# Moving the norms and the time steps of a state-space stage into its scan block, and a feed-forward norm into its stage by halves

## What was changed

In `q4_ffn` the norm's block is gone: the weights' block does the norm itself, in two halves of 4 tiles, and interleaves it with the first weights; TensorE turns the first half, does one product of it, turns the second half, and goes on. The down projection begins with the banks of tokens 4 to 7 and waits for `hh_lo` by rows, not for all of it. In `mamba` the small load, the norm and the time steps move into the scan block. The second norm's factor is computed from the variance (`var * (1 + EPS) + EPS * EPS`), so the rows are scaled once, `norm_w` is applied by ScalarE and VectorE as they read the turned rows out of PSUM, and x + xn is formed by ScalarE from per-row factors. The buffers of the time steps are parts of the scan's own tiles. The running sums are stored to DRAM and loaded back within the block.

```diff
-        with ExitStack() as pre:
-            xn = pre.enter_context(nc.sbuf_tensor(name + "xn", [P, NT, D], F32))
-            norm_transpose(nc, g, name + "n_", hT, xn)
...
+                statistics(0)
+                statistics(1)
+                normalise(0)
+                e.wait_ge(sh_in, 16)
+                dequantize(0)
+                low_rows(0)
+                dequantize(1)
+                normalise(1)
+                low_rows(1)
+                dequantize(2)
+                dequantize(3)
...
+                turn(0)
+                e.wait_ge(hT_lo, HALF_T)
+                product(0, 0, 0)
+                turn(1)
+                product(0, 1, 0)
+                e.wait_ge(hT_lo, NT)
+                product(0, 0, 1)
+                product(0, 1, 1)
+                for f in range(1, FT):
...
-                e.wait_ge(hh_lo, 2 * FT)
+                            product(f, m, h)
...
+
+                    for t in (4, 5, 6, 7, 0, 1, 2, 3) if f == 0 else range(NT):
+                        if f == 0 and t in (4, 0):
+                            e.wait_ge(hf_ready, 2 * FT - 2 if t else 2 * FT)
...
-        with ExitStack() as pre:
-            xn = pre.enter_context(nc.sbuf_tensor(name + "xn", [P, NT, D], F32))
-            norm_transpose(nc, g, name + "n_", hT, xn, rms_w=nw)
-        with ExitStack() as pre:
-            time_steps(nc, g, Chip(nc, pre, name + "t_"), hT, ts, td, a_dram, e_dram)
...
-        names = ("const_in", "cw_in", "full", "w_hi", "w_lo", "tapped", "active", "hc_ready", "hcw_ready", "sub_d",
+
+        HALF_T = NT // 2
+        NTC = TOK // HALF
+        xr = z[:, 2:4].rearrange("p a b n -> p (a b) n")
+        zz, az, ez, w1 = (z[:, 4 + n].rearrange("p b n -> p (b n)") for n in range(4))
+        dt, acs, E, dec = zz, ez, az, w1
+        dw = gate[:, 0, 0, :]
...
                 e.dma_start(dgn[:], d["dgn"].rearrange("g p a k -> p g a k")).then_inc(s["const_in"], 16)
+                for k in range(4, 8):
+                    load(k)
+                e.wait_ge(s["acs_ready"], NTC)
+                e.dma_start(a_dram, acs).then_inc(s["stored"], 16)
+                e.wait_ge(s["e_ready"], 1)
+                e.dma_start(e_dram, E).then_inc(s["stored"], 16)
+                e.wait_ge(s["stored"], 32)
+                load_sums(0)
+                load_sums(1)
...
+                def time_step(h):
+                    e.wait_ge(s["hT_lo"], DT * (h + 1))
...
+                turn_rows(0)
+                turn_rows(1)
+                e.wait_ge(s["dw_lo"], 1)
+                time_step(0)
+                time_step(1)
                 for item in (("B", 0), ("C", 0), ("h", 0), ("h", 1), ("g", 0)):
                     project(item, 0)
                     project(item, 1)
+                    if item == ("C", 0):
+                        turn_steps()
+                    if item == ("h", 0):
+                        turn_rest()
...
+                def residual(h):
+                    for t in range(h * HALF_T, (h + 1) * HALF_T):
+                        e.activation(x[:, t, :], x[:, t, :], ACT.Identity, scale=ra[:, t:t + 1], bias=rb[:, t:t + 1]
+                                     ).then_inc(s["resid"], 1)
...
+                split(1)
+                high_rows(0)
+                high_rows(1)
+                split(2)
+                split(3)
+                e.wait_ge(s["affine"], 2)
+                e.wait_ge(s["xr_ready"], NT)
+                residual(0)
+                e.wait_ge(s["zz_ready"], SEQS)
+                e.activation(az, zz, ACT.Abs).then_inc(s["az_ready"], 1)
+                e.wait_ge(s["az_ready"], 1)
+                e.activation(ez, az, ACT.Exp, scale=-1.0).then_inc(s["ez_ready"], 1)
+                e.wait_ge(s["w1_ready"], 1)
+                e.activation(az, w1, ACT.Ln).then_inc(s["ln_ready"], 1)
                 e.wait_ge(s["cw_in"], 16)
-                for item in (("B", 0), ("C", 0), ("h", 0), ("h", 1)):
+                newest_tap("B", 0)
+                residual(1)
+                newest_tap("C", 0)
+                e.wait_ge(s["acs_ready"], NTC)
+                e.activation(E, acs, ACT.Exp).then_inc(s["e_ready"], 1)
+                e.wait_ge(s["dif"], 1)
...
+                    e.tensor_scalar(ve[:, 1, cut], mv[:, cut, 1], 1.0 + EPS, EPS * EPS, ALU.mult, ALU.add
+                                    ).then_inc(s["var_ready"], 1)
...
+                def normalise(h):
+                    e.wait_ge(s["rs_ready"], h + 1)
+                    if h:
+                        e.wait_ge(s["turned"], HALF_T)
+                    for t in range(h * HALF_T, (h + 1) * HALF_T):
+                        e.tensor_scalar(xr[:, t % HALF_T, :], x[:, t, :], mv[:, t, 0:1], rs[:, 1, t:t + 1],
+                                        ALU.subtract, ALU.mult).then_inc(s["xr_ready"], 1)
...
+                statistics(0)
+                statistics(1)
+                normalise(0)
+                e.wait_ge(s["dw_hi"], 1)
+                e.tensor_tensor(dws.lo, dw, dws.hi_read, ALU.subtract).then_inc(s["dw_lo"], 1)
+                e.wait_ge(s["nw_in"], 32)
+                low_rows(0)
+                normalise(1)
+                low_rows(1)
+                e.tensor_scalar(ra[:], rs[:, 0, :], 1.0, None, ALU.add).then_inc(s["affine"], 1)
+                e.scalar_tensor_tensor(rb[:], mv[:, :, 0], -1.0, rs[:, 0, :], ALU.mult, ALU.mult
+                                       ).then_inc(s["affine"], 1)
+                e.wait_ge(s["a_ready"], 1)
+                ch.link(e.tensor_scalar(nA[:], nA[:], -1.0, None, ALU.mult))
+                for h in range(SEQS):
+                    e.wait_ge(s["dt_mm"], h + 1)
+                    e.tensor_scalar(zz[:, h * SEQ:(h + 1) * SEQ], ps[4 + h], hp[:, 0:1], None, ALU.add
+                                    ).then_inc(s["zz_ready"], 1)
...
                 e.wait_ge(s["cw_in"], 16)
+                convolve("B", 0)
+                convolve("C", 0)
+                for n in range(4):
+                    e.wait_ge(s["ts_turned"], n + 1)
+                    src = ps[(6, 7, 4, 5)[n]].rearrange("p (t h) -> p t h", t=4)
+                    e.tensor_copy(ts[:, 4 * (n % 2):4 * (n % 2) + 4, n // 2, :], src).then_inc(s["ts_copied"], 1)
+                e.wait_ge(s["ts_copied"], 4)
                 differences(0)
-                for item in (("B", 0), ("C", 0), ("h", 0), ("h", 1)):
+                e.wait_ge(s["ts_turned"], 5)
+                e.tensor_copy(td[:], ps[6].rearrange("p (t h) -> p t h", t=4)).then_inc(s["ts_copied"], 1)
+                for item in (("h", 0), ("h", 1)):
                     convolve(*item)
                 differences(2)
...
-def time_steps(nc, g, c_, hT, ts, td, a_dram, e_dram):
```

More of the change, by code:

```diff
@@ L268, in arrived, with half, turned @@
             return 16 * sum(loads(v) for v in range(u % 2, u + 1, 2))
+        def half(h):
+            return slice(h * HALF_T, (h + 1) * HALF_T)
+        def turned(t):
+            return 4 + t % 4
         def view(t, u):
@@ L301, in _, with statistics, low_rows @@
             def _(e):
-                e.wait_ge(sh_in, 16)
+                ch = Chain(e, dve)
                 done = [0]
+                def statistics(h):
+                    for t in range(h * HALF_T, (h + 1) * HALF_T):
+                        ch.step(e.bn_stats(st[:, t, :], x[:, t, :]))
+                    ch.wait()
+                    for t in range(h * HALF_T, (h + 1) * HALF_T):
+                        ch.step(e.bn_aggr(mv[:, t, :], st[:, t, :]))
+                    ch.wait()
+                    e.tensor_scalar(ve[:, half(h)], mv[:, half(h), 1], EPS, None, ALU.add).then_inc(var_ready, 1)
+                def normalise(h):
+                    e.wait_ge(rstd_ready, h + 1)
+                    if h:
+                        e.wait_ge(t_done, HALF_T)
+                    for t in range(h * HALF_T, (h + 1) * HALF_T):
+                        e.tensor_scalar(xn[:, t % HALF_T, :], x[:, t, :], mv[:, t, 0:1], rstd[:, t:t + 1],
+                                        ALU.subtract, ALU.mult).then_inc(xn_ready, 1)
+                def low_rows(h):
+                    for t in range(h * HALF_T, (h + 1) * HALF_T):
+                        sl = (slice(None), slice(None), slice(t * P, (t + 1) * P))
+                        e.wait_ge(hT_hi, t + 1)
+                        e.tensor_tensor(hT.lo[sl], ps[turned(t)].rearrange("p (a n) -> p a n", a=DT),
+                                        hT.hi_read[sl], ALU.subtract).then_inc(hT_lo, 1)
                 def dequantize(u):
@@ L347, in _ @@
             def _(e):
+                for h in range(2):
+                    e.wait_ge(var_ready, h + 1)
+                    e.tensor_tensor(rstd[:, half(h)], ve[:, half(h)], nhalf[:, 0:HALF_T], ALU.pow
+                                    ).then_inc(rstd_ready, 1)
                 for u in range(NW):
@@ L360, in split, with high_rows @@
```

(183 more changed lines are left out.)

118 lines of the change are left out of this document (11 added, 107 removed).

## The program it belongs to

```python
# feed-forward: 4-bit weights W1, W3, W2 are unpacked and scaled
h = jax.nn.silu(x @ W1.T) * (x @ W3.T)
return h @ W2.T
# state-space: in the stage, x is the layer norm xn of the running rows
residual = x
h = x * jax.lax.rsqrt(jnp.mean(x * x, axis=-1, keepdims=True) + EPS) * norm_w
proj = jnp.einsum('bsd,od->bso', h, in_proj_w)      # gate, hBC, dt
hBC = jax.nn.silu(causal_conv(hBC, conv_w, conv_b)) # -> hid, B, C
dt = jax.nn.softplus(dt + dt_bias)
A_full = -jnp.exp(A_log)[None, None, :] * dt
A_cs = jnp.cumsum(Ac, axis=-1)                      # per chunk; exp of it decays the scan
...
return residual + jnp.einsum('bsd,od->bso', y, out_proj_w)
```

## Where the time went without the edit

| | us |
|---|---|
| median of 3 runs (lowest to highest) | 2625.44 (2620.22 to 2627.13) |
| the profiled execution's own time | 2624.77 |
| its span in the trace | 2622.7 |
| TensorE matmul busy | 2382.1 (91%) |
| VectorE busy | 1674.2 (64%) |
| GpSimd busy | 1336.2 (51%) |
| ScalarE busy | 1315.6 (50%) |

### One profiled run, no edit

The page is one execution under the profiler, slowest core; times in us unless marked ns, Lnnn a source line. Parts: engine busy times, 40 slices in busy tenths (PEclk is TensorE's granted clock), DMA queues, the critical chain, the costliest instruction groups (busy, mean ns, idle before and its releaser), DMA issues. The chain is left out here.

```text
span 2622.7 us, 32589 instructions
## 1 busy us (share of the span) xinstructions
PE 2382.1 (91%) x12122; PEld 1839.7 (70%) x12122; DVE 1674.2 (64%) x2174; ACT 1315.6 (50%) x1910; POOL 1336.2 (51%) x881
## 2 busy tenths in 40 slices
PE   4995689999999999999999999999759987989986
PEld 4874468778778778878878878878648763565643
DVE  4554478578678678678678678668445534574424
ACT  2321367557557557557657657657423214325533
POOL 1222169669669669759759759759612210000000
PEclk9997799999999999999999999999879997989998
DMA  3430323323323323323323323323114312000001
GB/s 99 107 87 1 95 89 113 96 89 113 97 89 110 97 88 112 96 86 113 97 86 106 103 79 107 109 77 113 52 48 107 96 27 75 1 2 2 2 2 45
DMA packets 163260, 203.97 MB, mean 78 GB/s; under 512 B 24380, under 2 KB 86080, under 8 KB 162976
## 3 DMA queue, kind: packets, MB, share of 16 engines
q1 hardware_dynamic: 163104, 201.90, 26.1%
HBM read 198.37 MB, written 3.15 MB: 77 GB/s over the span
## 5 line engine op out<-in xcount | busy, mean ns | idle before, releaser
L1710 POOL TENSOR_TENSOR mamba_w_lo<-mamba_raw,mamba_w_hi 128x512 fp32r<-128x512 f32 x272 | 435.3, 1610 | 292.8 <-ACT mamba_w_hi L1574 292.8
L76 PE MATMUL psum<-mamba_hT_lo,mamba_w_hi 128*128 128x512 f32 x1152 | 461.7, 401 | 6.5 <-POOL mamba_w_lo L1710 6.5
L78 PE MATMUL psum<-mamba_hT_hi,mamba_w_lo 128*128 128x512 f32 x1152 | 456.0, 396 | 0.0
L77 PE MATMUL psum<-mamba_hT_hi,mamba_w_hi 128*128 128x512 f32 x1152 | 455.9, 396 | 0.0
L1729 POOL TENSOR_SCALAR mamba_L<-mamba_A,mamba_ts 128x256 f32<-128x256 f32 (+1 forms) x256 | 333.3, 1317 | 0.1
L1827 DVE TENSOR_TENSOR mamba_L<-mamba_L,mamba_cb 128x1536 f32<-128x1536 f32 x128 | 309.0, 2414 | 22.5 <-ACT mamba_L L1623 14.2
L1795 DVE SCALAR_TENSOR_TENSOR mamba_hid<-psum,mamba_cw,mamba_hid 128x1022 f32<-128x1022 f32 (+2 forms) x192 | 245.1, 1277 | 21.4 <-ACT mamba_hid L1581 16.8
L76 PEld LDWEIGHTS psum<-mamba_hT_lo,mamba_w_hi 128*128 128x128 f32 x1152 | 216.9, 188 | 56.6 <-POOL mamba_w_lo L1710 6.7
L78 PEld LDWEIGHTS psum<-mamba_hT_hi,mamba_w_lo 128*128 128x128 f32 x1152 | 216.7, 188 | 52.4
L77 PEld LDWEIGHTS psum<-mamba_hT_hi,mamba_w_hi 128*128 128x128 f32 x1152 | 217.1, 188 | 49.1
L350 POOL TENSOR_TENSOR ffn_w_lo<-ffn_deq,ffn_w_hi 128x512 fp32r<-128x512 f32 (+2 forms) x66 | 84.4, 1279 | 296.0 <-ACT ffn_w_hi L360 296.0
(11 more groups left out here) (284 smaller groups left out, 4975.1 us busy)
## 6 DMA issues: line engine op xcount, KB each, us to landing
mamba_A<-mamba_a_dram SPq DMA_DIRECT2D x128, 512.0 KB, 4.5
mamba_raw<-in_win SPq DMA_DIRECT2D x144, 256.0 KB, 2.7
mamba_raw<-in_wout SPq DMA_DIRECT2D x128, 256.0 KB, 2.6
mamba_Eb<-mamba_e_dram SPq DMA_DIRECT2D x128, 128.0 KB, 3.0
ffn_raw<-in_w SPq DMA_DIRECT2D x80, 128.0 KB, 3.5
ffn_scl<-in_s SPq DMA_DIRECT2D x80, 128.0 KB, 3.7
ffn_scl<-in_s SPq DMA_DIRECT2D x86, 64.0 KB, 2.4
ffn_raw<-in_w SPq DMA_DIRECT2D x20, 256.0 KB, 2.7
```

The lines of the kernel that those rows point to most:

```text
L76: e.matmul(out, wh, ml, start=start, stop=False)
L77: e.matmul(out, wh, mh, start=False, stop=False)
L78: return e.matmul(out, wl, mh, start=False, stop=stop)
L1710: e.tensor_tensor(w.lo[:, k % NSPLIT, :], raw[:, k % NRAW, :], w.hi_read[:, k % NSPLIT, :], ALU.subtract).then_inc(s["w_lo"], 1)
```

## On the chip

Faster: a run takes 3.0% less time than it did.

The changed kernel takes 2546.84 us (2542.66 to 2549.9, 4 runs) against 2625.72 us (4 runs): a ratio of 0.9699, 95% interval 0.9683 to 0.9715, 79 us less. The prediction was 2557 us, 2536 to 2580.

The account below looks back on a forecast made before the run. TensorE was taken to bound the steady scan, with gains only where it idles at three stage heads: 30 us (feed-forwards) + 38 us (state-space) = 68 us, so 2625 - 68 = 2557 us, range 2536 to 2580 us.

Parts of the forecast that it names:

- the steady scan stays as it is: State-space scan: TensorE is the limit, busy 1226.93 of 1260 us at granted clock 0.99, and the change leaves it alone.
- The feared loss of granted clock: Steady scan: clock 0.94 instead of 0.99 adds about 67 us, 13 before it, ending about 2637 us; chance of slower 0.03.
- VectorE's stream in order becomes the limit of the state-space head: State-space head: VectorE's 65.2 us less about 8 leaves 57 us of work; with 18 us of waits, about 75 us.
- The 18 us: State-space head: estimated waits on the turned rows, dt product, logarithm and running sums through DRAM.
- The forecast gain of 38 us: State-space head: about 75 us instead of 113.5 us (226.5 to 340 us), 38 us less.
- the feed-forward gains 15 us a stage: Both feed-forwards: 13 us at the head plus the 2.22 us down-projection wait make 15 us, twice, 30 us.
- The load and unpacking of the first weights behind the norm: Feed-forward head: weights arrive behind the norm in one block, so the 10.3 us from norm to first product go.
- Working by halves: Feed-forward head: second half's normalising and turning, about 6.5 us, goes behind the first product, except about 4 us of TensorE's transposes.
- The 2.22 us wait ahead of the down projection: Feed-forward, ahead of the down projection: this wait counts as saved, taking 13 us to 15 us a stage.
- the forecast 68 us: Whole kernel: 30 us from the two feed-forwards plus 38 us from the state-space head.

## Afterwards

### Why the time fell by 79 us, and which steps of the prediction held

The main cause: TensorE no longer stands idle at the heads of three stages (a head is the stretch before the stage's dense work) while a norm, and in the state-space stage the time steps, run in blocks of their own; of the 78.3 us by which the profiled span fell, 66.8 us are idle time of TensorE. The state-space head (end of the feed-forward's products to the first states) fell from 116.56 to 76.65 us and the two feed-forwards by 15.65 and 18.46 us, while the scan between them took 1582.39 us before and 1582.46 us after. With the state-space part alone changed the kernel took 2582.84 us against 2626.41 us beside it, and its head was 39.4 us shorter, which settles that share.

- That the steady scan stays as it is: right. The feared loss of granted clock there didn't come; 1,160 us of it show 1.00 before and after.
- That VectorE's stream in order becomes the limit of the state-space head, with 57 us of work and 18 us of waits, 75 us in all: right in size, and right in mechanism but for the end of the head. It has 57.95 us of work and 18.70 us of idle time, 76.65 us. The 18 us were an estimate, and that they came out is in part luck: about 12 us of the 18.70 are waits that were named (5.65 for the turned rows, 1.40 for the dt product, 2.22 for the exponential on the way to the logarithm, 2.83 for the running sums), the others are the start of the block, taps of the convolutions and decays. And the last 7.8 us are not VectorE's to shorten: the first states wait for ScalarE, and ScalarE for GpSimd, as they did for 7.8 us before (rows below). The forecast gain of 38 us was taken against 113.5 us, up to 340 us; the first states came at 343.06, against which 75 us make 41.6.

VectorE (DVE) in the kernel before; in brackets stands its idle time before the row and what ended it:

```profile
269.00 0.69 DVE L1982 TENSOR_TENSOR mamba_t_ws_lo<-mamba_t_w,mamba_t_ws_hi 128x512 fp32r<-128x512 f32 x1 [3.97 <-ACT mamba_t_ws_hi L2015]
...
275.27 0.75 DVE L1985 TENSOR_SCALAR mamba_t_zz<-psum,mamba_t_hp 128x512 f32<-128x512 f32 x1 [5.58 <-PE psum L78]
...
304.02 3.99 DVE L1812 SCALAR_TENSOR_TENSOR mamba_L<-mamba_A,mamba_ts,mamba_zero 128x256 f32<-128x256 f32 x8 [8.69 <-DMA mamba_A<-mamba_a_dram]
```

The changed kernel, and the end of its head (ACT is ScalarE, POOL GpSimd, PE TensorE):

```profile
237.60 0.75 DVE L2097 TENSOR_SCALAR mamba_z<-psum,mamba_hp 128x512 f32<-128x512 f32 x1 [1.40 <-PE psum L78]
...
260.71 2.73 DVE L1991 SCALAR_TENSOR_TENSOR mamba_L<-mamba_A,mamba_ts,mamba_zero 128x256 f32<-128x256 f32 x8
...
278.62 1.22 DVE L2011 TENSOR_TENSOR mamba_hc<-psum,mamba_ts 128x1024 f32<-128x1024 f32 x1
...
286.19 0.84 ACT L1765 ACTIVATE mamba_L<-mamba_L 128x768 f32<-128x768 f32 x1 [5.88 <-POOL mamba_L L1902]
...
287.65 2.05 PE L1554 MATMUL psum<-mamba_hcw,mamba_bt 128*128 128x128 f32 x8 [3.97 <-ACT mamba_bt L1729]
```

- Where the 32 us of VectorE's idle time went is in these waits: 8.69 us for the first running sums from DRAM are gone, behind the convolutions of B and C; the waits for the dt product fell from 8.02 to 1.40 us; 3.97 us for the dt weights and 3.5 us for the norms' factors from GpSimd are gone; the convolutions' waits for taps fell from 5.72 to 1.38 us, and those at the starts of blocks from 6.93 to 0.92. Of the causes one was undone by itself: with the time steps finished ahead of the first projection, still in one block, the head took 6.2 us more. How the other 33.7 us divide between the weights loaded ahead, the missing barriers, the new order and the second norm folded into one scaling was not tried one by one.
- That the feed-forward gains 15 us a stage: right in sum (15.65 and 18.46), wrong in its terms. The load and unpacking of the first weights behind the norm was put at the 10.3 us that they took after it. Held back until the whole norm was done, in the same block, they cost 5.28 us: hidden behind the norm, the unpacking and splitting of two weight tiles sit in VectorE's and ScalarE's streams and stretch the norm from 14.5 to 19.4 us. Working by halves was put at 2.5 us, 6.5 us of normalising and turning less 4 us of transposes; with the norm whole the feed-forwards took 5.74 and 5.0 us more. The transposes of the second half took only 1.67 us out of the products.
- Two things that the prediction didn't have nearly cancelled each other. The norm alone is 5.9 us shorter in the new block (14.5 us, measured with the norm whole and the first weights held back, instead of 20.4). 1.5 us of that come ahead of the first normalising, where the statistics in halves hide a wait of 1.75 us for the factors from GpSimd. 4.4 us lie in the turning, where TensorE had waited for VectorE to empty one of two PSUM banks (the memory that it writes to) and now has four; that the number of banks does it is read from these waits and was not tried by itself. And the up projections became slower, every 0.2333 us a matmul instead of 0.2267, because 320 bytes of small tiles now lie ahead of the weights in SBUF: with these tiles moved behind, the changed kernel took 2539.53 us instead of 2546.84, and with an unused tile of 320 bytes in the same place the kernel before took 2629.12 us instead of 2621.77. For the 528 matmuls of a stage that is 3.5 us.
- The 2.22 us wait ahead of the down projection is gone, as forecast. The terms measured in the first feed-forward then add up to 5.28 + 5.74 + 5.9 + 2.22 - 3.5 = 15.6 us. That the forecast 15 us came out is luck: one term too large, one too small and two that were missing.

Of the 11 us by which the gain exceeds the forecast 68 us, about 7 are not the change's, as far as one profiled execution of each kernel shows: 4.5 us in the routed and attention stages, whose code is the same, and 2.8 us in the second feed-forward, where the kernel before was granted 0.93 of the clock at the start of the products and 0.97 in the down projection, and the changed kernel 0.95 and 1.00. In the state-space head the granted clock was 0.71 before and 0.83 after; TensorE's 225 matmuls there took 3.5 us less (55.21 to 51.74), so at most about that much of the 39.9 us, by this estimate, is the clock's.

The Trainium skill, page "DMA: Bandwidth & Descriptors", section "Rules for kernel authors", advises to issue a transfer early, compute, and wait for it late. The runs agree, with a limit: of the 10.2 us from the first load's issue to the product only 5.28 us were gained by issuing early. The wait for the transfer (6.8 us) was hidden whole, but unpacking and splitting, now inside the norm, made the norm 4.9 us longer.

### What to carry to other kernels

Price the head of a stage by the busiest in-order stream in it: its work, plus the waits that remain, gave 75 us where 76.65 us were measured. Read the waits one by one, and follow the chain to the head's last step, which here was on two other engines. A sum that comes out does not vouch for its terms: undo each by itself. A load that goes behind other work takes its unpacking with it, so count only what leaves the streams that are then the limit. When small tiles are added, look again at the step of the matmuls; here it was better to put them behind the large ones.

### What the runs showed of the hardware

The place of the weight tiles in SBUF changed the pace of a dense stream of matmuls by 2.9%: at a granted clock of 1.00, 512 columns followed each other every 0.2267 us with the tiles in their old place and every 0.2333 us with them 320 bytes further on, in the kernel before and in the changed one alike. The down projections go at 0.2333 us in both kernels. In the four other kernels the step goes with the place too. Which tile matters, and which alignment, is open.

The Trainium skill, page "TensorE: Matmul & The Clock Gate", section "Wait — 56ns, not 53.3ns?", states 215.7 ns from start to start for 512 columns at the full clock. No stretch of the feed-forward or state-space projections reaches that, with new weights loaded for every matmul; for these streams the measured 226.7 and 233.3 ns decide.
